# Quadratic product moved to the second pass, split parts stacked, shared expert placed in the tails, blank slot rows written from SBUF

**Trace summary.** How to read it: one execution, slowest core, us unless ns; L and a number is a source line. 1 busy time by engine, 2 the same in 40 slices (tenths; PEclk the granted TensorE clock), 3 DMA queues, 4 the chain that set the end, 5 groups by cost and what they waited for, 6 DMA issues and landing times. The chain is left out here.

```text
span 2049.7 us, 31606 instructions
## 1 busy us (share of the span) xinstructions
PE 1623.1 (79%) x11452; PEld 1500.0 (73%) x11452; DVE 1106.1 (54%) x3175; ACT 1021.8 (50%) x1872; POOL 1024.3 (50%) x741
## 2 busy tenths in 40 slices
PE   4777859983177989994259999999999999999900
PEld 3666747773156777773259999999999999999900
DVE  4635515677344753676524445555555555555556
ACT  2454415555144654664234455555555655555533
POOL 1523301377645531188740026666666666666644
PEclk9888979995578999996579999999999999999955
DMA  4587852455322122353233358778888788877764
GB/s 140 192 267 239 292 198 83 135 173 181 110 78 94 72 78 67 118 172 123 90 130 113 111 163 162 159 157 162 181 169 162 159 161 168 174 161 159 125 174 173
DMA packets 174121, 308.77 MB, mean 151 GB/s; under 512 B 20425, under 2 KB 121718, under 8 KB 172944
## 3 DMA queue, kind: packets, MB, share of 16 engines
q1 hardware_dynamic: 109056, 216.54, 33.2%
q0 software_dynamic: 62976, 88.23, 22.9%
q10 hardware_dynamic: 1936, 2.00, 0.3%
HBM read 183.60 MB, written 178.85 MB: 177 GB/s over the span
## 5 line engine op out<-in xcount | busy, mean ns | idle before, releaser
L572 POOL DMA_INDIRECT y_d<-eo,sx x320 | 503.0, 1572 | 394.8 <-ACT eo L795 218.3
L1275 PE MATMUL bank<-eh,wh 128*128 128x256 f32 x1536 | 446.1, 290 | 0.0
L1277 PE MATMUL bank<-eh,wl 128*128 128x256 f32 x1536 | 430.3, 280 | 0.0
L1276 PE MATMUL bank<-el,wh 128*128 128x256 f32 x1536 | 429.8, 280 | 0.0
L467 POOL DMA_INDIRECT xe_d<-row,dsti x256 | 268.9, 1050 | 88.2 <-issue 81.1
L1276 PEld LDWEIGHTS bank<-el,wh 128*128 128x128 f32 x1536 | 289.8, 189 | 0.0
L1275 PEld LDWEIGHTS bank<-eh,wh 128*128 128x128 f32 x1536 | 289.7, 189 | 0.0
L1277 PEld LDWEIGHTS bank<-eh,wl 128*128 128x128 f32 x1536 | 289.1, 188 | 0.0
L1201 DVE TENSOR_TENSOR hf<-bank,sa 128x512 f32<-128x512 f32 x192 | 132.6, 691 | 198.1 <-ACT sa L770 198.1
L770 ACT ACTIVATE sa<-bank 128x512 f32<-128x512 f32 x192 | 114.8, 598 | 230.3 <-PE bank L1277 230.3
L1276 PE MATMUL bank<-wl,hh 128*128 128x256 f32 x768 | 217.3, 283 | 0.0
(11 more groups left out here) (220 smaller groups left out, 3475.5 us busy)
## 6 DMA issues: line engine op xcount, KB each, us to landing
xe_d<-in_blank SPq DMA_DIRECT2D x32, 1445.0 KB, 15.9
xg<-xe_d SPq DMA_DIRECT2D x160, 289.0 KB, 3.2
wld<-in_w SPq DMA_DIRECT2D x96, 256.0 KB, 5.1
xa<-in_x SPq DMA_DIRECT2D x16, 512.0 KB, 3.8
xh_d<-xh SPq DMA_DIRECT2D x16, 512.0 KB, 3.5
xl_d<-xl SPq DMA_DIRECT2D x16, 512.0 KB, 3.0
xh<-xh_d POOLq DMA_DIRECT2D x16, 512.0 KB, 4.0
xl<-xl_d POOLq DMA_DIRECT2D x16, 512.0 KB, 4.8
```

The source lines that it names most:

```text
L572: pool.indirect_dma_start(y_d, bass.IndirectOffsetOnAxis(ap=sx[buf][:, t, 0:1], axis=0), eo[buf][:, t, :], None, bounds_check=NT + CAP - 1 ...
L1275: nc.tensor.matmul(dst_, ah, bh, start=start, stop=False, **kw)
L1276: nc.tensor.matmul(dst_, ah, bl, start=False, stop=False, **kw)
L1277: return nc.tensor.matmul(dst_, al, bh, start=False, stop=stop, **kw)
```

**Timings so far.**

- time, median of 3 (lowest to highest): 2046.82 us (2045.17 to 2047.56)
- profiled execution: time, span: 2051.52 us, 2049.7 us
- PE / PEld / DVE / ACT / POOL busy: 79% / 73% / 54% / 50% / 50%
- granted TensorE clock, mean: 0.892
- DMA, mean: 151 GB/s

**Task.**

```python
# attention, per batch; G = 64
attn = relu(einsum('bgid,bgjd->bgij', qq, qkk) / G + bias) ** 2
quad_out = einsum('bgij,bgje->bgie', attn, vg)
lin_kv = einsum('bgnd,bgne->bde', lk, vg) / n          # a sum over all tokens of the batch
lin_out = einsum('bgnd,bde->bgne', lq, lin_kv)
out = ln((silu(x @ Wg.T + bg) * (quad_out + lin_out)) @ Wo.T + bo)
...
# experts: N = 8192 tokens, top 4 of 32, cap = 1280 slots an expert
dest = where(pos < cap, fe * cap + pos, E * cap)
buf_tok = full(E * cap + 1, N).at[dest].set(tok)       # slots that no token takes point past the end
h = silu(xe @ w1) * (xe @ w3)
y = zeros((N + 1, DIM)).at[buf_tok].add((h @ w2) * buf_w)
z = silu(xf @ sw1) * (xf @ sw3) @ sw2                  # the shared expert
```

**Modification.**

- Pass a no longer multiplies attention weights and values, nor copies the product out. Values `vt` and weights `at` are kept for the whole batch, and pass b adds the product into the PSUM bank that holds the linear part. The adds of a kept copy (`mixed` on VectorE, an identity product on TensorE) go.
- High and low parts of the 64-row operands are stacked on the 128 partitions: the linear part takes two products instead of three, and the sum for `lin_kv` two instead of three.
- The copy `yo` goes; the first norm reads PSUM.
- 16 chunks of the shared expert run in the tail of the first batch, 12 in that of the second, 4 after it.
- Blank slot rows are written from one SBUF row a partition, repeated by a broadcast, in place of a DRAM array. Their token number is past the end of `y_d`, and the indirect DMA drops rows out of bounds, so that the spare rows of `y_d` and their clearing go.
- The slot computation has one operation less, and the counts use bank 7.

```diff
@@ first batch, pass a, sync queue
-                            sp.dma_start(xe_d[e * CAP:(e + 1) * CAP, :].rearrange("(p s) r -> p (s r)", p=P),
-                                         blank.rearrange("(p s) r -> p (s r)", p=P)).then_inc(s_clear, 16)
+                            sp.dma_start(xe_d[e * CAP:(e + 1) * CAP, :].rearrange("(p s) r -> p s r", p=P),
+                                         blank_row[:, :].unsqueeze(1).to_broadcast([P, ST, ROW])).then_inc(s_clear, 16)
@@ expert outputs
-                                            eo[buf][:, t, :], None, bounds_check=NT + CAP - 1, oob_is_err=True,
+                                            eo[buf][:, t, :], None, bounds_check=NT - 1, oob_is_err=False,
@@ pass a, PE
-                def weigh(g):
-
-                    pe.wait_ge(d_at, g + 1)
-                    for c in range(KH):
...
-                        for t in range(TB):
-                            ins = nc.tensor.matmul(bank[QO_BANK[c]][:, t * P:(t + 1) * P], vt[:, t, c * P:(c + 1) * P],
-                                                   at[:, t * P:(t + 1) * P], start=True, stop=True)
...
-                    three(bank[7][:, :], pbh[:, t, :], pbl[:, t, :], vh[:, t, :], vl[:, t, :], False, False, True) \
-                        .then_inc(p_kv, 1)
+                    nc.tensor.matmul(bank[7][:, :], pb[:, t, :], vh[:, t, :], start=False, stop=False, skip_group_check=True)
+                    nc.tensor.matmul(bank[7][0:QK, :], pb[:, t, 0:QK], vl[:, t, :], start=False, stop=False,
+                                     skip_group_check=True).then_inc(p_kv, 1)
@@ pass b, PE, mix
-                    ins = three(bank[2 + c % 2][:, :], kvh[:, c * P:(c + 1) * P], kvl[:, c * P:(c + 1) * P],
-                                lqh[:, cols(m)], lql[:, cols(m)], True, not adds)
-                    if adds:
-                        ins = nc.tensor.matmul(bank[2 + c % 2][:, :], ident, qo_all[:, c, cols(m)], start=False, stop=True)
+                    nc.tensor.matmul(mix_[:, :], kvd[:, c * P:(c + 1) * P], lq[:, cols(m)], start=True, stop=False,
+                                     skip_group_check=True)
+                    nc.tensor.matmul(mix_[:, :], kvl[:, c * P:(c + 1) * P], lq[:, cols(m)], start=False, stop=False,
+                                     skip_group_check=True)
+                    for t in range(TB):
+                        ins = nc.tensor.matmul(mix_[:, t * P:(t + 1) * P], vt[:, m * TB + t, c * P:(c + 1) * P],
+                                               at[:, m * BLK + t * P:m * BLK + (t + 1) * P], start=False, stop=(t == TB - 1),
+                                               skip_group_check=True)
@@ shared expert, PE (ACT and DVE have a function of the same name and order)
+        TAIL = ((4, 4, 4, 4), (3, 3, 3, 3))
...
+            def shared(n, b):
+
+                first, q = shared_of(b, NB)[0], n % 2
...
+                if n < last_shared(b):
+                    turn_e(n + 1, 0, xs[(n + 1) % GC], arrived)
...
+                up(n, q, 0, (1 + 3 * q, 2 + 3 * q), n < first + 2)
+                if n > first:
+                    down(n - 1, 1 - q, 0, 3, lambda: pe.wait_ge(a_eo, n - 1) if n > 1 else None)
@@ pass b, PE, body of a round
+                    for n in shared_of(b, m)[:2]:
+                        shared(n, b)
...
+                    for n in shared_of(b, m)[2:3]:
+                        shared(n, b)
                     if on[4]:
-                        count(g - 4, on[0])
+                        count(g - 4, on[3])
+                    for n in shared_of(b, m)[3:]:
+                        shared(n, b)
```

More of the change, by code:

```diff
@@ L34, in build_program @@
     ROW = blank.shape[1]
[L35 removed]
+    TOP = 1 << 18
     HUGE = 3.0e38
     G64 = 64
[L38 removed]
+    ZW = 256
     NPOS = pos_emb.shape[0]
@@ L178, in build_program @@
         hl = [sb(f"hl{i}", [P, KD, CH * P], F32R, c3) for i in range(2)]
+        xg = [sb(f"xg{i}", [P, CH, ROW], F32, c3) for i in range(NXB)]
         sx = [sb(f"sx{i}", [P, CH, 2], I32, c3) for i in range(NXB)]
@@ L268, in build_program, with shared_of, last_shared @@
         LAG = 4
-        PE_ADDS = (1, 3)
+        TAIL = ((4, 4, 4, 4), (3, 3, 3, 3))
+        NTAIL = tuple(sum(t) for t in TAIL)
+        def shared_of(b, m):
+            i = m - NB
+            first = sum(NTAIL[:b]) + sum(TAIL[b][:i])
+            return list(range(first, first + TAIL[b][i])) if i >= 0 else []
+        def last_shared(b):
+            return sum(NTAIL[:b + 1]) - 1
         def blocks_b(b, body):
@@ L296, in _ @@
                 (gbi[:, :], bg), (vb[:, :], bv.partition_broadcast(P)), (ob[:, :], bo.partition_broadcast(P)),
-                (cst[:, :], consts),
+                (cst[:, :], consts), (blank_row[:, :], blank),
             ):
                 sp.dma_start(dst_, src).then_inc(s_load, 16)
[L301 to L304, removed]
             sp.wait_ge(s_ext, 5)
@@ L353, in pass_a, with load_w, load_c, store_z @@
                 settled(sp)
+            def load_w(parts):
+                for j, w in enumerate(parts):
+                    sp.dma_start(wld[:, j], w.rearrange("(k p) n -> p k n", p=P)).then_inc(ld_w, 16)
+            def load_c(n):
+                sp.dma_start(xs[n % GC][:, :, :], xf_d[n * CH * P:(n + 1) * CH * P, :].rearrange("(p t) d -> p t d", t=CH)) \
+                  .then_inc(ld_c[n % GC], 16)
+            def store_z(n):
+                sp.wait_ge(a_eo, n + 1)
+                sp.dma_start(y_d[n * CH * P:(n + 1) * CH * P, :].rearrange("(p t) d -> p t d", t=CH), ez[n % GC][:, :, :]) \
+                  .then_inc(st_z[n % GC], 16)
             def pass_b(b):
@@ L370, in body @@
                             load_x(xb, g - 1, ld_xb)
+                    if m == NB - 1:
+                        sp.wait_ge(p_lo, (b + 1) * (NB * KH))
+                        load_w((sw1, sw3, sw2))
+                        for n in range(shared_of(b, NB)[0], shared_of(b, NB)[0] + GC):
+                            sp.wait_ge(st_xf[n // 2 % NRB], 16 * (n // 2 // NRB + 1))
+                            load_c(n)
+                    for n in shared_of(b, m):
+                        ahead = n + GC
+                        if ahead <= last_shared(b):
+                            sp.wait_ge(p_et, n + 1)
+                            sp.wait_ge(st_xf[ahead // 2 % NRB], 16 * (ahead // 2 // NRB + 1))
+                            load_c(ahead)
+                        if n > shared_of(b, NB)[0]:
+                            store_z(n - 1)
                 blocks_b(b, body)
+                store_z(last_shared(b))
                 sp.wait_ge(st_x2, (b + 1) * (16 * NB))
@@ L375, in pass_b @@
                     sp.wait_ge(st_xf[q], 16 * len(range(q, (b + 1) * NB, NRB)))
+                if b + 1 < NBATCH:
+                    for q in range(GC):
+                        sp.wait_ge(st_z[q], 16 * len(range(q, NTAIL[0], GC)))
                 settled(sp)
             attention(sp, "sp", pass_a, pass_b)
[L379 to L393, removed]
+            for n in range(sum(NTAIL), NC):
                 load_c(n)
-            sp.wait_ge(d_wl, 1)
             load_w((w1[0], w3[0], w2[0]))
-            slots = xe_d.rearrange("(e p s) r -> e p s r", p=P, s=ST)
             def load_g(e, c, buf):
+                slots = xe_d[e * CAP:(e + 1) * CAP, :].rearrange("(p s) r -> p s r", p=P)
                 s0 = (c % NCH) * CH
[L402 to L415, removed]
+                sp.dma_start(xg[buf][:, :, :], slots[:, s0:s0 + CH, :]).then_inc(ld_xg[buf], 16)
+            for q in range(NRB):
+                sp.wait_ge(st_row[q], 16 * TB * TOPK * len(range(q, NBLK, NRB)))
+            for c in range(NXB):
+                load_g(0, c, c)
+            for n in range(sum(NTAIL), NC):
+                store_z(n)
             def pair(i, first, last):
@@ L718, in body @@
                         expo(g - 4)
+                    if m == NB:
+                        split_w(b, 0)
+                        e_high(shared_of(b, m)[0], shared_of(b, m)[0] % 2, 0)
+                    for n in shared_of(b, m)[:2] if m > NB else ():
+                        shared(n, b)
                     if on[1] or on[2] or on[3]:
@@ L797, in weighted @@
                 ins.then_inc(a_eo, 1)
-            split_w(0, 0)
-            e_high(0, 0)
-            for n in range(NC):
-                e_high(n + 1, (n + 1) % 2)
-                silu(n, n % 2)
+            e_high(sum(NTAIL), 0, 0)
+            for n in range(sum(NTAIL), NC):
+                e_high(n + 1, (n + 1) % 2, (n + 1) % 2)
+                silu(n, n % 2, 2 + n % 2)
                 h_high(n, n % 2)
-                if n > 0:
-                    plain(n - 1)
-                if n == 2:
-                    split_w(1, 1)
+                if n > sum(NTAIL):
+                    plain(n - 1, 6 + (n - 1) % 2)
+                else:
+                    split_w(2, 1)
             def pair(i, first, last):
@@ L851, in _ @@
```

(103 more changed lines are left out.)

317 lines of the change are left out of this document (140 added, 177 removed).

**Predicted.** The prediction took TensorE to bound the experts, VectorE and GpSimd the tails, and blank writes the first pass a. Its terms, -144 + 70 - 32 - 25 + 14 = -117 us, rounded to -122, gave 1925 us, range 1865 to 1980.

**After the run.** Run time went up by 9.0%.

The changed kernel takes 2233.88 us (2229.68 to 2235.83, 4 runs) beside 2047.19 us of the kernel before on the same chip: a ratio of 1.090, 95% interval 1.087 to 1.093. It is 9% slower. The profiled execution has a span of 2234.0 us against 2049.7 us.

A forecast was written before the change was run, and what follows sets the result against it.

The forecast's parts named there:

- -144 us for shared chunks taken out of the TensorE-bound stretch: Experts' stretch: taking 28 of 32 shared chunks out, at 5.16 us each, removes 144 us.
- +70 us for the tails: Both tails of pass b together: growth of 70 us from the shared chunks run there, 40 to 130 possible.
- -32 and -25 us for the two passes a: Pass a: second batch saves 4 us a block, 32 us; first batch, where DMA stays the limit, saves 25 us.
- +14 us for pass b: Pass b: gains the 3.84 us product, loses identity and FP32R products; about 1 us a block, 14 us over both batches.
- the sum (-117 us): Whole kernel: -144 + 70 - 32 - 25 + 14 = -117 us, rounded to -122 us for a shorter start.
- About the same DMA time: Blank writes from SBUF: more, smaller packets, about the same DMA time, since 512 KB stores land in 2.9 us.
- the way to a slower kernel: Blank writes take twice as long, some 140 us more, and tails grow 150 us: near 2130 us; slower given 0.03.
- TensorE is busy 46.6 of 52 us, I take 4 us a block: Pass a, second batch: TensorE nearly always busy, so dropping its products saves 4 us a block, 32 us.
- the 82 us of TensorE work: Tails: moved chunks come back in part as 82 us of TensorE work at full clock, twice that at the tail's clock.
- the 40 to 130 us that the forecast allowed: Tails of pass b: possible range for the growth of both together, around the 70 us taken.
- Dropping blank outputs: nothing: Experts: dropping blank outputs relieves DMA where TensorE is the limit, so no time gained.

**Why the prediction was wrong.**

The forecast was 1925 us, from a sum of -144 us for shared chunks taken out of the TensorE-bound stretch, +70 us for the tails, -32 and -25 us for the two passes a, and +14 us for pass b. The kernel takes 2234 us, 187 us more than before instead of 122 us less. By the stages of the two profiles, the sum (-117 us) and the outcome (+184 us) are 301 us apart: 149 us in the rounds of pass b, 65 us in the first pass a, 41 us in the second, 35 us in the tails with the shared expert, 11 us in the experts. (Pass a makes values and the sum over all tokens, pass b gates, output, norms and routing. The rounds are the 8 steps of pass b that bring in a new block, the tail the 4 after them.)

**The main cause is the dropped copy of the attention output out of PSUM, which the sum did not contain.** The change listed it, and the prediction looked at pass b only for TensorE's own work (about 1 us a block). But that copy freed the two banks of the output projection at once. Without it they wait for the first norm of the block before, behind VectorE's statistics and two other norms on ScalarE. TensorE was idle for 152 us before the projections, against 14.5 us in the kernel before. With the copy put back alone the kernel took 2105.4 us instead of 2233.9 us, and the rounds of pass b shrank by 134 of the 163 us that they had grown. The clock fell with the waits: in the rounds of the first batch the granted clock was 0.84, and 0.95 with the copy. The Trainium skill, "TensorE: Matmul & The Clock Gate", section "HAM oscillation — how this bites in real kernels", describes a loop whose wait in every turn throttles the clock in every turn. The trace agrees: around one of these pauses, of 11.17 us, the clock was 1.00 before, 0.53 in the 4.3 us after it, and 1.00 from there.

**"About the same DMA time" for the blank writes was wrong.** The prediction judged small pieces by stores of 512 KB that landed in 2.9 us each, a time for one transfer in a quiet stretch and no rate of a full queue. Writing the blank rows as 1156 B pieces, the DMA engines moved 215 GB/s at 96% busy; a write landed in 21.9 us instead of 15.9 us (medians), four took 11.6 us to issue instead of 2.5 us, and each load of an input block stood behind them. The first pass a grew by 40 us, where 25 us less was forecast: its work ended 28 us later, and then the engines waited at their meeting for the sync engine, which still issued writes (VectorE 31.9 us, 12 us more than it waited there before). With the rows from DRAM alone the kernel took 2186.8 us, 47 us less; the same writes in the kernel before, with blank outputs dropped, cost 45 us. The forecast named this as the way to a slower kernel, at 140 us. The idea behind it was sound: in pieces of 4624 and 2312 B from SBUF, and with the copy back, the first pass a ended at 239 us, 44 us sooner than in the kernel before. The Trainium skill, "DMA: Bandwidth & Descriptors", section "How a descriptor splits into AXI transactions", says that a piece which does not start on a multiple of 256 B also fetches the bytes from the multiple below, and pays for them. That fits the direction, but no run here separates the start of a piece from its length.

**"TensorE is busy 46.6 of 52 us, I take 4 us a block" for pass a was wrong.** A busy share of 90% was read as a bound, in the busiest stretch at that; over the whole of this pass TensorE was busy 164 of 198 us. Pass a of the second batch got 9 us longer after losing 3.84 us of products a block, and its granted clock fell from 0.91 to 0.74. With both causes above put back it took 203.0 us at 0.77, and with the same products added there again, as idle work, 194.7 us at 0.89. One profile each does not show that the products made it shorter (with the real product moved back, four profiles gave 199 to 203 us), but they cost nothing: the kernel took 2064.7 us with them and 2065.2 us without, so they fill waits of a chain over the other engines. In pass b the moved product costs: moving it back took 22 us off the rounds, though the adds came back with it. The forecast's +14 us for pass b was right in sign. With the copy in place the rounds were 28 us longer than before; 22 of these are the product, and the rest was not taken apart.

**The tails were mis-sized.** Taking 28 chunks of 5.16 us out was put at 144 us, and the tails' growth at 70 us. A chunk is 40 records and not 44, so 4.69 us and 131 us; and the 82 us of TensorE work that were to come back are the price of 16 chunks, not of 28. Tails and shared expert together gained 39 us in the changed kernel, and 26 us once the copy and the DRAM rows were back; so the chunks cost about 92 and 105 us in the tails, inside the 40 to 130 us that the forecast allowed. The waits of the first tail in the changed kernel (waiting, released by, us in total, times, longest):

```profile
POOL xe_d L479 <- DVE dsti L1173: 69.2, 4, 22.5
DVE el L1051 <- ACT eh L693: 28.0, 8, 6.6
ACT sa L698 <- PE bank L1313: 27.7, 14, 4.1
DVE hf L1056 <- ACT sa L698: 21.9, 12, 4.1
ACT eh L693 <- PE bank L1398: 19.6, 3, 10.9
PEld bank L1398 <- DMA xs<-xf_d: 18.7, 2, 10.5
```

GpSimd's scatter waits for the slots that VectorE computes, and the others are passed around the engines. This reads as a chunk's own chain between routing steps, not as one busy engine; no run tested it, and a better order in the tails was not tried.

**"Dropping blank outputs: nothing" was near.** DMA share in the experts fell from 0.81 to 0.67, and the time did not; with the outputs dropped in the kernel before, the experts took 748.8 us instead of 746.6 us. In the changed kernel they took 758.0 us, which the sum did not contain: 4.75 instead of 4.69 us a chunk, and 2.6 us in the first chunk, after a wait for its input. Putting the experts' input tiles back to their place in SBUF gave 6.4 us of it back; why is open.

With the copy put back, the product moved back to pass a and the blank rows in larger pieces, the changed kernel took 2010.1 us, 0.982 of the kernel before: the rest of the change does gain, by far less than the sum said.

**What to carry to other kernels.**

- Before dropping a copy out of PSUM, ask who waits for the bank and when its new reader comes in its engine's order. Here a copy of 1.2 us on ScalarE saved 8 us a block.
- A busy share of 90% is no bound: look for the wait that ends last in the loop. Here work that filled such waits was free, and the clock was lower without it; the same work moved to the rounds of pass b cost 11 us a batch.
- Bulk writes should be priced by the rate of a full queue with the same piece size, and by what stands behind them in that queue. Here the other engines also waited up to 35 us at a meeting for the one that issued them.

**What the runs showed of the hardware.**

- While blank rows were written from SBUF, all DMAs together moved 215 GB/s at 96% DMA share with 1156 B pieces, and 310 GB/s at 82% with pieces of 4624 and 2312 B.
- Writes in small pieces held the engine that issues them: four blank writes took 11.6 us to issue, and the last eight 51.4 us. From a DRAM array in one block, the same bytes took 2.5 and 5.9 us.
- More products on TensorE did not make a stage longer: 899 instead of 675 records in 194.7 instead of 203.0 us, with the granted clock up from 0.77 to 0.89 of 2.4 GHz.
- Two pauses of TensorE cost its clock: 0.53 in the 4.3 us after a pause of 11.17 us, and 0.86 in the 20 us after a wait of 4.8 us.
- The order of tiles in SBUF changed a stretch in which TensorE is never idle by 6.4 of 758 us; a chunk of 40 matmul records took 4.75, 4.73 or 4.69 us.
